# Weight quantisation moved into the first attention of a four-layer transformer kernel, with column-tiled values and longer lags

### Which function is being tuned?

```
# layer 0: 16 heads of 64, q, k, v = split(modulate(layernorm(x)) @ W_qkv, 3)
attn = softmax(einsum('bqhd,bkhd->bhqk', q, k) * 64 ** -0.5)
x = x + g_msa * (einsum('bhqk,bkhd->bqhd', attn, v).reshape(B, T, 1024) @ W_out + b_out)
x = x + g_mlp * (gelu(modulate(layernorm(x)) @ W1 + b1) @ W2 + b2)
# layer 1: 16 heads of 8 with rotary embedding, then a gated MLP
# layer 2: every linear map is a "bitlinear", with quantised weights
scale = 1.0 / clip(mean(abs(w)), 1e-5)
w_q = clip(round(w * scale), -1, 1) / scale
# layer 3: linear attention
```

### What was edited?

1. `pair_values` writes each head's 64 output rows alone: the first head to partitions 0 to 63, the second to 64 to 127 of the same 256 columns of bank 6, with a 64-column weight each, alternating between the heads. ScalarE copies all with one instruction of 128 x 256.
2. The turn of a pair comes two steps after its scores (`TURN_LAG`), the values three (`VALUE_LAG`); `prob` has six slots, two of them in `ta`. The reciprocal of pair `s - 1` is taken in step `s`, behind the first maximum. `UNIT_STEP` has its empty step at the batch's result, now at step 3 of the next batch.
3. The sums of absolute weights are reduces on VectorE in steps 5 to 11, two a step; the product with ones is behind the values of pair 9 in step 12, ScalarE copies it, VectorE makes the scales in step 13.
4. The weights are quantised by VectorE in steps 14 to 31, in 24 pieces of three operations (384 or 512 columns; `wi`, `wf`, `wg`, `wo` together as one piece with nine instructions), two pieces a step in steps 14 to 19, one a step after. The bf16 result of a piece lies on the memory of its own source. The `w2q` copy, ScalarE's sums and GpSimd's quantising are gone.

```diff
+        UNIT_STEP = [(0, 1), (2, 3), (4, 5), (), (6, 7), (8, 9), (10,), (11,)]
+        SLOTS = 6
+        TURN_LAG, VALUE_LAG = 2, 3
+        PIECES = [(name, lo) for name, width in (("wa0", P), ("wa1", 2 * ADA), ("wa2", 6 * P), ("wa3", OUT6),
+                                                 ("wa4", 6 * OUT6), ("wi", 4 * P), ("wm1", 2 * FF), ("wm2", FF))
+                  for lo in range(0, width, 4 * P if name == "wi" else PIECE[name])]
+        SUM_STEP = 5
+        SUMS = ["wa0", "wa1", "wa2", "wa3", "wa4_0", "wa4_1", "wa4_2", "wa4_3", "wa4_4", "wa4_5", "wi", "wm1", "wm2",
+                "wa4"]
+        TOTAL_STEP = SUM_STEP + len(SUMS) // 2
+        DOUBLE = len(PIECES) - (PAIRS - TOTAL_STEP - 2)
...
# TensorE, pair_values
-                for a in range(2):
-                    for k in range(QT):
-                        n = 2 * p + a
-                        m = mm(bank[6][:, a * SEQ:(a + 1) * SEQ], vs[:, b % 2, k, c * P:(c + 1) * P],
-                               pT[:, n % 4, k, :], start=(k == 0), stop=(k == QT - 1))
+                for k in range(QT):
+                    for a in range(2):
+                        m = mm(bank[6][a * DH0:(a + 1) * DH0, 0:SEQ],
+                               vs[:, b % 2, k, c * P + a * DH0:c * P + (a + 1) * DH0],
+                               pT[:, (2 * p + a) % 4, k, :], start=(k == 0), stop=(k == QT - 1))
                 m.then_inc(S("a0_PV"), 1)
+                if p == TOTAL_STEP - VALUE_LAG:
+                    pe.wait_ge(S("wsum"), 1)
+                    mm(bank[6][:, SEQ:SEQ + len(QUANT)], ones[:, :], wsum[:, :], start=True, stop=True
+                       ).then_inc(S("wsum_mm"), 1)
...
# ScalarE, take_outputs0
-                for a in range(2):
-                    r = slice(a * DH0, (a + 1) * DH0)
-                    m = acti(aT[r, p % 8, :], bank[6][r, a * SEQ:(a + 1) * SEQ], ACT.Copy)
-                m.then_inc(S("a0_aT"), 1)
+                acti(aT[:, p % 8, :], bank[6][:, 0:SEQ], ACT.Copy).then_inc(S("a0_aT"), 1)
...
# VectorE, quantised(u, k): step k of piece u
+                if k == 0:
+                    if u == 0:
+                        after(mark_scales[0])
+                    else:
+                        dve.wait_ge(S("wq"), WHOLE_BY[u - 1])
+                    for j, w in enumerate(names):
+                        src = wa2s[:, lo:lo + width] if w == "wa2" else part(w2s, W2, w, lo, lo + width)
+                        m = ts(to[:, j * width:(j + 1) * width], src, wscale[0:r, QI[w]:QI[w] + 1], MAGIC, ALU.mult,
+                               ALU.add)
+                    mark_whole[0] = mark(m)
+                elif k == 1:
+                    after(mark_whole[0])
+                    mark_whole[0] = mark(ts(to, to, MAGIC, 1.0, ALU.subtract, ALU.min))
+                else:
+                    after(mark_whole[0])
+                    for j, w in enumerate(names):
+                        ts(whole_weight(w, lo, lo + width), to[:, j * width:(j + 1) * width], -1.0, None, ALU.max
+                           ).then_inc(S("wq"), 1)
...
# VectorE, the loop
+            for s in range(PAIRS + VALUE_LAG + 1):
                 if s < PAIRS:
                     top0(2 * s)
+                if 1 <= s <= PAIRS:
+                    worth0(s - 1)
+                prepared(s, 0)
                 for i in units[0:1]:
                     take_keys(i)
                 if s < PAIRS:
                     top0(2 * s + 1)
+                prepared(s, 1)
+                if turned_pair is not None:
+                    take0(2 * turned_pair)
+                prepared(s, 2)
                 for i in units[1:2]:
                     take_keys(i)
+                prepared(s, 3)
+                if turned_pair is not None:
+                    take0(2 * turned_pair + 1)
+                prepared(s, 4)
...
# GpSimd, behind the first attention
-            pool.wait_ge(S("wscale"), 1)
...
-                pool.tensor_scalar(src, src, wscale[0:r, j:j + 1], MAGIC, ALU.mult, ALU.add).then_inc(S("wq_step"), 1)
-                pool.tensor_scalar(src, src, MAGIC, 1.0, ALU.subtract, ALU.min).then_inc(S("wq_step"), 1)
-                return pool.tensor_scalar(dst, src, -1.0, None, ALU.max)
```

More of the change, by code:

```diff
@@ L19 @@
+import itertools
 import concourse.bass as bass
@@ L179, in cond_seq_kernel @@
         prob, aT = views(big[:, :], (4, QT * SEQ), (8 * SEQ,))
+        more, = views(ta.rearrange("p t d -> p (t d)"), (2, QT * SEQ))
         qT, kT = (v.rearrange("p s (c k) -> p s c k", c=8) for v in (qT, kT))
         vs = vs.rearrange("p s (k d) -> p s k d", k=QT)
-        pT, prob = (v.rearrange("p s (k q) -> p s k q", k=QT) for v in (pT, prob))
+        pT, prob, more = (v.rearrange("p s (k q) -> p s k q", k=QT) for v in (pT, prob, more))
+        prob = [prob[:, n] for n in range(4)] + [more[:, n] for n in range(2)]
         aT = aT.rearrange("p (c q) -> p c q", c=8)
@@ L460, in _ @@
                 pool.tensor_tensor(a4s[:, 2:3], a4s[:, 2:3], halves[0:NB, 0:1], ALU.pow).then_inc(S("ada_rstd"), 1)
-                for which in BEHIND.get(name, ()):
-                    weights_of(*which)
-            for name in ("wi", "wf"):
-                weights_of(name)
             deviation("n1b")
-            for name in ("wg", "wo", "wm1", "wm2"):
-                weights_of(name)
             for tag in list(DEVIATIONS)[2:]:
@@ L562, in _ @@
                     take_unit(i)
[L563 to L582 removed]
+                if s >= VALUE_LAG:
+                    take_outputs0(s - VALUE_LAG)
             act.wait_ge(S("t_mm"), 1)
@@ L973, in _ @@
                 unit(i)
-            for s in range(PAIRS + 3):
+            for s in range(PAIRS + VALUE_LAG + 1):
                 units = step_units(s)
+                turned_pair = s - TURN_LAG if TURN_LAG <= s < PAIRS + TURN_LAG else None
                 if s < PAIRS:
@@ L1050, in _ @@
                     normed_T("n1a", 1)
-            pe.wait_ge(S("a1_qkv"), 3)
-            pe.wait_ge(S("wsum"), len(QUANT))
-            mm(bank[4][:, 0:len(QUANT)], ones[:, :], wsum[:, :], start=True, stop=True).then_inc(S("wsum_mm"), 1)
             for n in range(4 * NB):
@@ L1227, in hidden_product @@
                     m = mm(bank[2 * (t % 2) + 2 + s][:, :], qiT[:, 0, t * P:(t + 1) * P],
-                           part(w2q, W2, "wm1", s * FF, (s + 1) * FF), start=True, stop=True)
+                           whole_weight("wm1", s * FF, (s + 1) * FF), start=True, stop=True)
                 m.then_inc(S("m2_mm"), 1)
@@ L1247, in _ @@
                     for c in range(4):
-                        m = mm(two(6 + r // 4)[:, r % 4, :], hqT[:, r % 2, c, :], part(w2q, W2, "wm2", c * P, (c + 1) * P),
+                        m = mm(two(6 + r // 4)[:, r % 4, :], hqT[:, r % 2, c, :], whole_weight("wm2", c * P, (c + 1) * P),
                                start=(c == 0), stop=(c == 3))
@@ new lines, in _, with weight_scales @@
+            mark_sums = [0]
+            def weight_scales(k):
+                if k == 0:
+                    dve.wait_ge(S("wsum_out"), 1)
+                    mark_scales[0] = mark(tt(wclip[:, :], wclip[:, :], part(tabs, TAB, "inv_n")))
+                elif k == 1:
+                    after(mark_scales[0])
+                    mark_scales[0] = mark(ts(wclip[:, :], wclip[:, :], 1e-5, None, ALU.max))
+                elif k == 2:
+                    after(mark_scales[0])
+                    mark_scales[0] = mark(V.reciprocal(wscale[:, :], wclip[:, :]))
@@ L1532, in _, with prepared @@
+            mark_whole = [0]
+            def prepared(s, at):
+                if SUM_STEP <= s < TOTAL_STEP and at in (0, 3):
+                    weight_sum(2 * (s - SUM_STEP) + at // 3)
+                if s == TOTAL_STEP + 1:
+                    weight_scales(at)
+                for j, u in enumerate(pieces_of(s)):
+                    if 0 <= at - 2 * j < 3:
+                        quantised(u, at - 2 * j)
             for i in range(4, 8):
                 take_keys(i)
-            for s in range(PAIRS + 3):
+            for s in range(PAIRS + VALUE_LAG + 1):
@@ L1626, in _ @@
             low_parts(NB - 1)
-            dve.wait_ge(S("wsum_mm"), 1)
-            link(tt(wclip[:, :], bank[4][:, 0:len(QUANT)], part(tabs, TAB, "inv_n")))
-            link(ts(wclip[:, :], wclip[:, :], 1e-5, None, ALU.max))
-            V.reciprocal(wscale[:, :], wclip[:, :]).then_inc(S("wscale"), 1)
             dve.wait_ge(S("a1_taken"), 4 * NB)
```

160 lines of the change are left out of this document (80 added, 80 removed).

### Where does the old version spend its time?

The page is one execution under the profiler, slowest core; times in us unless marked ns, Lnnn a source line. Parts: engine busy times, 40 slices in busy tenths (PEclk is TensorE's granted clock), DMA queues, the critical chain, the costliest instruction groups (busy, mean ns, idle before and its releaser), DMA issues.

```text
span 575.8 us, 8155 instructions
## 1 busy us (share of the span) xinstructions
PE 445.2 (77%) x2640; PEld 344.1 (60%) x2641; DVE 376.4 (65%) x904; ACT 320.5 (56%) x989; POOL 193.6 (34%) x189
## 2 busy tenths in 40 slices
PE   5889999999999976855799899889997252064574
PEld 5567677677677754634799789879454141013354
DVE  3355547546566624495988699787228919979884
ACT  1564553663564628578578878755442573174252
POOL 1044332433344412001739468110561203353101
PEclk9999999999999997998789899999679565555587
DMA  8920000000000000000000000000000000000001
GB/s 323 442 89 2 0 1 1 1 2 2 0 2 1 1 1 1 1 0 1 1 2 1 1 2 1 2 2 1 0 0 2 1 0 0 0 3 0 0 2 36
DMA packets 3842, 13.33 MB, mean 23 GB/s; under 512 B 372, under 2 KB 2420, under 8 KB 3284
## 3 DMA queue, kind: packets, MB, share of 16 engines
q1 hardware_dynamic: 3800, 12.80, 5.6%
HBM read 12.28 MB, written 0.52 MB: 22 GB/s over the span
## 4 chain that ended last, share of the span: by engine, by line
PE 53%; DVE 23%; ACT 11%; issue 7%; POOL 4%; DMA 1%; POOLq 0%; SPq 0%; ACTq 0%; DVEq 0%
PE bank L954 8%; PE bank L883 6%; PE bank L906 6%; PE bank L926 4%; ACT big L483 4%; PE bank L940 4%; POOL big L392 3%; DVE area L1311 3%; PE bank L1019 3%; PE bank L911 3%; PE bank L968 3%; PE bank L869 2%; DVE area L1314 2%; DVE tab_ L1311 2%; PE bank L1165 2%
## 5 line engine op out<-in xcount | busy, mean ns | idle before, releaser
L392 POOL TENSOR_TENSOR big<-big,rrec 128x512 f32<-128x512 f32 x64 | 65.2, 1039 | 119.9 <-DVE rrec L1505 119.9
L483 ACT ACTIVATE tab_<-bank,nmax 128x256 f32<-128x256 f32 x128 | 59.2, 467 | 32.5 <-DVE nmax L1455 30.5
L883 PE MATMUL bank<-vpad,xT 128*128 128x96 f32 x512 | 71.2, 285 | 7.6 <-DVE xT L1461 7.4
L483 ACT ACTIVATE big<-bank,nmax 128x256 f32<-128x256 f32 x128 | 59.0, 472 | 24.0 <-PE bank L906 13.6
L883 PEld LDWEIGHTS bank<-vpad,xT 128*128 128x128 f32 x512 | 65.5, 200 | 11.5 <-DVE xT L1461 10.5
L483 ACT ACTIVATE area<-bank 128x512 f32<-128x512 f32 (+3 forms) x68 | 37.1, 550 | 60.4 <-PE bank L911 18.5
L1489 DVE TENSOR_REDUCE nmax<-bank 128x2 f32<-128x512 f32 x64 | 41.7, 685 | 36.8 <-PE bank L926 36.8
L954 PE MATMUL bank<-area 128*128 128x256 f32 x256 | 60.6, 380 | 0.9 <-ACT big L483 0.9
L483 ACT ACTIVATE big<-bank 64x256 f32<-64x256 f32 (+1 forms) x73 | 29.5, 405 | 47.6 <-PE bank L954 35.9
L1497 DVE COPY area<-bank 128x512 f32<-128x512 f32 x64 | 42.8, 686 | 17.8 <-PE bank L940 17.8
L1455 DVE TENSOR_REDUCE nmax<-bank 128x2 f32<-128x512 f32 x64 | 43.5, 680 | 12.0 <-PE bank L860 11.7
(11 more groups left out here) (221 smaller groups left out, 909.5 us busy)
## 6 DMA issues: line engine op xcount, KB each, us to landing
w2s<-w SPq DMA_DIRECT2D x1, 4352.0 KB, 26.5
rows<-row SPq DMA_DIRECT2D x1, 1600.0 KB, 10.9
w0s<-w SPq DMA_DIRECT2D x3, 512.0 KB, 6.9
w1s<-w SPq DMA_DIRECT2D x1, 1408.0 KB, 15.8
w0s<-w SPq DMA_DIRECT2D x1, 1024.0 KB, 12.9
xs<-x SPq DMA_DIRECT2D x1, 512.0 KB, 4.3
out<-tab_ SPq DMA_DIRECT2D x2, 256.0 KB, 2.3
tabs<-tab SPq DMA_DIRECT2D x1, 421.5 KB, 5.3
```

What stands on the lines that cost most here:

```text
L392: pool.tensor_tensor(prob[:, n % 4], prob[:, n % 4], rrec0[:, n % 4, :].unsqueeze(2).to_broadcast([P, QT, SEQ]), ALU.mult).then_inc(S("a0_ ...
L483: return nc.scalar.activation(o, i, f, **kw)
L883: m = mm(bank[4 + gslot][:, o:o + v(k).shape[1]], A.pT[:, half, k, q * P:(q + 1) * P], v(k), start=(k == 0), stop=(k == QT - 1))
```

### How long did it take before?

| | |
|---|---|
| median of 3 runs | 571.14 us (568.64 to 576.99) |
| span of the profiled execution | 575.8 us; of the runs only 576.99 is longer than this span, so it is taken as this execution's own time, 1.2 us around the span |
| TensorE busy | 445.2 us, 77% |
| VectorE busy | 376.4 us, 65% |
| ScalarE busy | 320.5 us, 56% |
| GpSimd busy | 193.6 us, 34% |
| mean granted clock of TensorE | 0.866 |

### What did the forecast say?

TensorE was taken to pace the first attention (busy 47.9 of 50 us). Savings of 3.2 (loop), 1.1 (drain), 1.6 (behind it) and 6.0 (second attention) sum to 11.9 us, giving 559 us; range 546 to 574.

### What happened to the run time?

New time over old: 0.958, so faster.

The kernel after takes 547.07 us (median of 4 runs, 545.47 to 549.48) beside 569.89 us before (median of 4 runs on the same chip, 568.61 to 576.99): a ratio of 0.958, 95% interval 0.951 to 0.965. The forecast was 559.0, or 12 us gained; it is 22.8, and 547.07 lies near the low end of the range of 546 to 574. Timed again in a later session, the same kernel stood at 0.960 (0.954 to 0.966), 551.5 us; 0.955 to 0.960 had been expected, and its loop of 31 steps took 157.8 us beside 157.6. An execution over 1.5% above the fastest of its kernel is called slow and is left out of ratios and medians; the profiled executions of experiments 5, 6 and 8 are slow ones, and of them only the stages of the first attention are used.

What follows compares the result with a forecast made beforehand.

Steps and rivals of the forecast that it cites:

- rival A: First attention: VectorE hardly binds, holds fall into its idle time and it runs ahead over the steps; 548 us, chance 0.20.
- VectorE's load in steps 14 to 30: First attention: VectorE leads, with quantising and waits for GpSimd; 98.4 us in all, 4.8 each in steps 22 to 26.
- Taking the larger of the two engines step by step: First attention: each step costs the larger of TensorE's and VectorE's time; together 173.3 us against 176.5.
- Values in column tiles: First attention, values of a pair on TensorE: 1.06 us for 1.73, like the scores block, 0.67 less a step.
- rival B: First attention, values: the columns do not overlap, 0.67 us lost in 12 steps where TensorE binds; 567 us, chance 0.13.
- The first half: First attention, steps 0 to 13: 74.9 us, the columns giving 7 us.
- The hold: Steps 14 to 31: GpSimd delays VectorE's second and third quantising operations by 0.4 us each, 0.8 a step.
- rival C: First attention: GpSimd's two operations hold VectorE as one, 0.6 us more in 18 steps; 570 us, chance 0.14.
- The drain: Behind the last scores: values and copies 2.1 us shorter, VectorE's last step about 1.0 later; net -1.1 us.
- Behind the loop: ScalarE's 4.04 us weight sum goes, but TensorE waits for VectorE, held by GpSimd's clearing; 1.6 us gained.
- Second attention: At its head GpSimd's quantising goes, ending VectorE's holds and TensorE's idle time, perhaps its low clock; 6.0 us gained.
- Rival D: From step 14 TensorE's idle gaps lower its clock, making the kernel slower: +25 us, 584 us, chance 0.13.

Runs made afterwards that it cites:

- experiment 5: Kernel after without the column tiles (full outputs of values again): ratio 0.987 to the kernel before, 561.7 us.
- 6: Kernel after with the old lags 1 and 2, and the old places of the reciprocal and the empty step: ratio 0.980, 560.0 us.
- 8: Kernel after with GpSimd normalising only an eighth of the columns: ratio 0.949, 540.1 us.
- experiment 4: Kernel before with column tiles, lags 2 and 3 and six slots, weights handled as before: ratio 0.945, 539.5 us.
- experiment 11: Kernel after with quantising on GpSimd from its clearing's end on, that clearing put behind VectorE's last normalising: ratio 0.939, 538.5 us.

### Why was the prediction wrong, point by point?

The sign and most terms were right; the forecast of 12 us was half of what came. The range of 546 to 574 holds 547.07 only because it was stretched to rival A, whose reason did not come true; the forecast's own 552 to 565 does not.

**The failed step is VectorE's load in steps 14 to 30**, forecast as 98.4, measured as 82.97, 15.4 too much (8.9 of them in steps 14 to 23, 60.45 for 51.55, where TensorE alone takes 49.94). The mechanism, VectorE leading and GpSimd holding it, was right in steps 24 to 31; its terms were mis-sized, and so steps 14 to 17, 22 and 23 were given to VectorE although they ran at TensorE's 4.0 and 5.4. Both traces, with the hold and nearly without, take it apart for a no-unit step with one piece, forecast as 2.9 + 1.1 + 0.8 = 4.8 and measured as 3.82. The base is 2.48, because instructions that follow each other overlap by 0.08 of their durations, and the reciprocal counts 0.09 and not 0.2; a piece is 0.84 for the same reason; the hold is 0.50. That is 1.0 too much a step, and over 17 steps with 23 pieces (0.42 x 17 + 0.26 x 23 + 0.3 x 17) 18 us, somewhat more than the miss. The overlap could have been read from the starts in the trace of before wherever VectorE had no idle time; I had multiplied durations:

```profile
97.74 0.68 DVE L1489 TENSOR_REDUCE nmax<-bank 128x2 f32<-128x512 f32 x1
98.34 0.68 DVE L1497 COPY area<-bank 128x512 f32<-128x512 f32 x1
...
99.67 0.68 DVE L1497 COPY area<-bank 128x512 f32<-128x512 f32 x1
100.27 0.17 DVE L1505 RECIPROCAL rrec<-rsum 128x4 f32<-128x4 f32 x1
```

**Taking the larger of the two engines step by step** was wrong on top: steps 14 and 15 hold 2.48 + 1.68 us of VectorE's work and at least 0.5 of hold, over 4.6, and took 4.01 and 4.00, TensorE's pace; it fell behind there and caught up in 16 and 17. With the old lags step 15 took 5.58, and steps 14 to 30 took 92.6. What binds is the sum over several steps. This explains why, with VectorE busy 48.1 of 50 us, the tiles were still worth 6.9 us there (experiment 5).

**Values in column tiles**: 1.06 forecast, 1.01 measured in the same view, and 16.3 us for the tiles alone; the block of scores was the right neighbour, and rival B is out. **The first half** (74.9 and 74.65) was right in sum, but by errors that cancel: steps 0 to 2 took 13.0 for 12.5 and the product with ones 0.3 for nothing, while steps 5 and 10, where I had VectorE lead with the sums, took 11.2 for 12.1. The sums on VectorE cost 0.2 and not the 1.2 that these two steps were given. **The hold**: mechanism and place right (first operation untouched, entry between GpSimd's two instructions), size 0.50 for 0.8. Its spread in the kernel after:

```profile
L1293 DVE TENSOR_SCALAR tab_<-w2s,wscale x25: 254/390/1115, 97.9 to 181.9; 128x384 f32<-128x384 f32 x17, 128x128 f32<-128x128 f32 x5, 128x512 f32<-128x512 f32 x3
L1293 DVE TENSOR_SCALAR tab_<-tab_ x24: 349/592/992, 98.7 to 182.9; 128x384 f32<-128x384 f32 x17, 128x512 f32<-128x512 f32 x4, 96x384 f32<-96x384 f32 x2, 128x128 f32<-128x128 f32 x1
```

The medians are 0.39 and 0.59; four of the 49 come to 0.99 or more, so rival C (held for both instructions) is out as the rule. The place that behaves like C throughout is the small matrices' piece, four operations of 128 columns in a row without a maximum between them:

```profile
167.63 2.48 DVE L1293 TENSOR_SCALAR tab_<-w2s,wscale 128x128 f32<-128x128 f32 x4
```

**The drain**: -1.1 forecast, 0.0 measured. What the tiles and lags saved, 2.3 by experiment 4, VectorE's late last step took; I had given it 1.0. **Behind the loop**: 1.6 forecast, 1.54 measured, with the clearing next as named. **Second attention**: 6.0 forecast, 5.3 measured, 4.2 to 5.7 if the second profiles of before and after (126.79 and 122.20) are taken in; the parts of its upper bound, 3.2 and 3, add up to 6.2 and not to the 6.5 written there. The casts of keys, 2.55 and 1.44 in the earlier trace rows, are now

```profile
L1695 DVE CAST kaM<-kaT 32x256 fp32r<-32x256 f32 x15 | 4.3, 284 | 5.7 <-ACT kaT L488 5.3
```

0.28 on average. The full clock came only from 262 on, not from the first head as I had written:

```profile
250.00:262.00 12.00, 9.07 (x53) 8.83 (x54) 9.12 (x20) 10.07 (x33) 0.72 (x2) 0.72 0.00 1
262.00:290.00 28.00, 27.10 (x223) 25.21 (x222) 25.55 (x67) 22.60 (x82) 0.72 (x2) 1.00 0.01 2
```

**Rival A** is nearest to what happened, 548 for 547, but not by its reason: VectorE does bind, and holds do cost 5 us; it is the base and the pieces that are shorter. Its "2.9 + 1.1 without any hold" was the same mis-sized term. **Rival D** hardly came. TensorE waits for VectorE in steps 24 to 30, as in

```profile
171.79 0.63 PE L919 MATMUL bank<-tabs,big 128*128 128x128 f32 x4 [1.96 <-DVE area L1476]
...
176.27 0.63 PE L919 MATMUL bank<-tabs,big 128*128 128x128 f32 x4 [0.64 <-DVE area L1476]
177.46 0.63 PE L919 MATMUL bank<-tabs,big 128*128 128x128 f32 x4 [0.56 <-DVE area L1476]
178.01 1.08 PE L932 MATMUL bank<-area 128*64 128x256 f32 x8
```

mostly in gaps of about 0.6 us, with one of 1.96 at the piece of the small matrices, and keeps 1.00. In the second profile of the same kernel the same two waits of 1.96 and 0.51 stand there, and behind them the clock is at the 1.2 GHz level for 3 us (row of a stretch, then TensorE in time):

```profile
173.50:176.50 3.00, 3.00 (x14) 1.69 (x16) 3.00 (x7) 2.31 (x9) 2.37 (x2) 0.50 0.00 0
...
173.38 1.98 PE L932 MATMUL bank<-area 128*64 128x256 f32 x8
175.28 1.83 PE L905 MATMUL bank<-area 64*128 64x256 f32 x8
```

The values block takes 1.98 for 1.08, but steps 14 to 30 only 83.17 for 82.97, since VectorE leads there. So D's mechanism exists and is worth 0.2 us here.

**The judgement of the parts** was wrong even so. I had the tiles and lags given back by VectorE, and the weights' move worth 7.6 behind the loop. The latter is right to within 0.8 (6.9 by the stages), but its price is a loss of 10.6 in the first attention, drain included, against tiles and lags alone. The change is faster because of its first two parts and in spite of the third.

### What carries over to other kernels?

Cost a busy in-order engine by the distance between the starts of its instructions where it has no idle time, and compare two engines over as many steps as the lags let one fall behind, not step by step. Work that is moved to an idle engine is free only in the steps where that engine has room: sixteen pieces cost 1.6 us where TensorE's step was 4.0 us or more, eight cost 8.4 where it was mostly 3.1. When a change has three parts, time each alone: here the third one lost 3.6 us by the stages and about 7 by the ratios inside a gain of 23, and with a third of the pieces and the clearing placed differently the kernel stands at 0.932 instead of 0.959, the mean of its two sessions.

### What did the runs show of the hardware?

- Two 64-column halves of the array fed from all 128 partitions overlap as well as two 64-row halves: eight instructions of values take 1.08, eight of scores 1.14.
- A GpSimd operation from memory to memory also held VectorE's products of two tensors in memory (4.04 for two of 128 columns beside one of 4.15 in experiment 11; one takes 0.28 elsewhere); I had counted scalar operations and casts only. The Trainium skill (SBUF — State Buffer, Who interferes with whom) says that whoever issues first has the shared ports for a whole instruction; this pair agrees in length.
- The granted clock stayed at 0.50 also while TensorE was busy throughout: in the kernel with tiles and lags alone it was busy 10.00 of 10 us at a clock of 0.50 from 380 to 390, after 9.37 of 10 at 0.90. Before the fall it had waited 0.63 us and then done six products out of 4 partitions in 2.20 us. One and the same kernel had this stretch in 53.1 and in 59.6 us. What decides it wasn't found.
